# A decoder layer for 16 sequences: latent scores computed once with tokens on partitions, float32 products of the latent branch replaced by split pieces, and new orders on every engine

### What is the reference?

```python
pooled = x.reshape(B, nlat, chunk, D).mean(axis=2)        # nlat 64, chunk 4
rq = (x @ rq_w + rq_b).reshape(B, S, 4, 16).transpose(0, 2, 1, 3)
rkv = pooled @ rkv_w + rkv_b
rk, rv = jnp.split(rkv, 2, axis=-1)
...
lscores = jnp.einsum('bhsd,bhld->bhsl', rq, rk) * lscale
lscores = jnp.where(lat_allowed[None, None], lscores, NEG)
lattn = jax.nn.softmax(lscores, axis=-1)
lattn = jnp.where(lat_allowed.any(-1)[None, None, :, None], lattn, 0.0)
lat_out = jnp.einsum('bhsl,bhld->bhsd', lattn, rv)
lat_out = lat_out.transpose(0, 2, 1, 3).reshape(B, S, 64)
remote = lat_out @ rout_w + rout_b
remote_h = remote.reshape(B, S, 16, 16).transpose(0, 2, 1, 3)
gate = jax.nn.sigmoid(local @ gl_w + remote_h @ gr_w)
mixed = gate * local + (1.0 - gate) * remote_h
...
return mixed @ out_w + out_b
```

### What does the change do?

The latent scores are computed once, with tokens on partitions, from a 128-row query operand (high part above, low part below) and from keys in two pieces. VectorE takes the maxima from that bank, ScalarE takes the exponentials of the same bank, eight of them with the negated maximum as bias and the sum as a second output, GpSimd multiplies by the inverse sums, and TensorE transposes the shares. The latent output is then computed with features on partitions in four column strips, ScalarE keeps its high part and VectorE its low part, and the remote product takes two passes of split pieces, which also carry its bias; the separate transpose of the latent output and the bias product are gone. GpSimd builds the blocked keys, the layer norms use the means without a negated copy, and the bias of the attention output and of the last product is added by one product for both tiles. The maxima of the local scores go straight from SBUF into the stacks instead of by DRAM. The preparation of the weights is cut into pieces that use the PSUM banks of the probabilities and stand at several places of the first two turns. Every engine has a new order of jobs; TensorE's reaches back four turns. The difference of local and remote heads stays on VectorE.

```diff
-DENSE = (("crossq", 3), ("xT", 0), ("cross", 3), ("crossT", 3), ("remote0", 2), ("crossout", 3), ("maxT", 1),
-         ("q", 0), ("k", 0), ("remote1", 2), ("heads0", 2), ("heads1", 2), ("ctxT", 2), ("latout", 1), ("v0", 0),
-         ("latents", 0), ("mixT", 2), ("v1", 0), ("ffnT", 3), ("attn", 2), ("u", 2), ("latmaxT", 0), ("ffn", 3),
-         ("latT", 1), ("x1T", 2), ("latscores", 0))
+DENSE = (("latents", 1), ("x1T", 3), ("v1", 1), ("crossq", 3), ("latscores", 1), ("u", 3), ("cross", 3),
+         ("remote1", 2), ("latprobT", 1), ("crossT", 3), ("latout", 1), ("xT", 0), ("ffnT", 4), ("q", 0),
+         ("ctxT", 2), ("heads0", 2), ("heads1", 2), ("crossout", 3), ("maxT", 1), ("k", 0), ("ffn", 4),
+         ("mixT", 2), ("v0", 0), ("attn", 2), ("remote0", 1))
...
             @per_batch
             def move_maxima(q):
                 sp.wait_ge(read["maxT"], q.b + 1)
-                sp.dma_start(max_dram[q.p], negmaxT[:, :]).then_inc(max_out, 16)
-                sp.wait_ge(max_out, 16 * q.b + 16)
-                sp.dma_start(qs[q.p][SR:SR + 2, :, :],
-                             max_dram[q.p].rearrange("(n h) s -> n h s", n=2)).then_inc(max_in, 16)
+                for n in range(2):
+                    sp.dma_start(qs[q.p][SR + n:SR + n + 1, :, :],
+                                 negmaxT[n * H:(n + 1) * H, :]).then_inc(max_in, 16)
...
+            @per_batch
+            def latent_keys(q):
+
+                wait_apart(pool, (rk_parts, 2 * q.b + 2))
+                blocks = [LD, LH, NL]
+                pool.tensor_tensor(rk_lo[:, :], rk_sum[0:LD, :], rk_hi[0:LD, :].bitcast(F32), ALU.subtract
+                                   ).then_inc(rk_split, 1)
+                pool.tensor_tensor(rk_blocks[0][:, :, :], rk_hi[:, :].bitcast(F32).unsqueeze(1).to_broadcast([P, LH, NL]),
+                                   headrow[:, :].unsqueeze(2).to_broadcast([P, LH, NL]), ALU.mult).then_inc(rk_blocked, 1)
+                pool.wait_ge(rk_split, q.b + 1)
+                pool.tensor_tensor(rk_blocks[1][:, :, :], rk_lo[:, :].bitcast(F32).unsqueeze(1).to_broadcast(blocks),
+                                   headrow[0:LD, :].unsqueeze(2).to_broadcast(blocks), ALU.mult).then_inc(rk_blocked, 1)
+
+            @per_batch
+            def latent_shares(q):
+
+                wait_apart(pool, (latinv_ready, 2 * q.b + 2))
+                shares = latprob[:, :, :, :].rearrange("p k h l -> p (k h) l")
+                pool.tensor_tensor(shares, shares, latinv[:, :].unsqueeze(2).to_broadcast([P, NT * LH, NL]), ALU.mult
+                                   ).then_inc(latprob_ready, 1)
+
...
             @per_batch
             def latents(q):
                 src = dense("latents")
-                dve.wait_ge(done["latents"], q.b + 1)
-                dve.tensor_scalar(rk_sum[:, :], src[0:LD, S:S + NL], 1.0 / CHUNK, rkb[:, 0:1], ALU.mult, ALU.add
-                                  ).then_inc(rk_ready, 1)
-                dve.tensor_scalar(rqT[:, :], src[0:LD, 0:S], rqb[:, 0:1], None, ALU.add)
-                for half_rows in range(2):
-                    rows = slice(half_rows * NL, (half_rows + 1) * NL)
+                dve.wait_ge(rq_hi, q.b + 1)
+                dve.wait_ge(rk_parts, 2 * q.b + 2)
+                for j in range(2):
+                    rows = slice(j * NL, (j + 1) * NL)
                     rv = src[rows, S + NL:S + NL + LD].rearrange("p (n j d) -> p n j d", n=2, j=2)
-                    dve.scalar_tensor_tensor(rv_blocks[rows, :, half_rows, 0:HD], rv[:, :, half_rows, :],
-                                             1.0 / CHUNK,
-                                             rvb[rows, :].rearrange("p (n j d) -> p n j d", n=2, j=2)[:, :, half_rows, :],
-                                             ALU.mult, ALU.add)
-                dve.wait_ge(rk_ready, q.b + 1)
-                dve.tensor_tensor(rk_blocks[:, :, :], rk_sum[:, :].unsqueeze(1).to_broadcast([LD, LH, NL]),
-                                  headrow[:, :].unsqueeze(2).to_broadcast([LD, LH, NL]),
-                                  ALU.mult).then_inc(read["latents"], 1)
+                    bias = rvb[rows, :].rearrange("p (n j d) -> p n j d", n=2, j=2)
+                    ins = dve.scalar_tensor_tensor(rv_blocks[q.p][rows, :, j, :], rv[:, :, j, :], 1.0 / CHUNK,
+                                                   bias[:, :, j, :], ALU.mult, ALU.add)
+                ins.then_inc(rv_ready, 1)
+                dve.scalar_tensor_tensor(rqT[LD:P, :], src[LD:P, 0:S], rqb[LD:P, 0:1], rqT[LD:P, :].bitcast(F32),
+                                         ALU.add, ALU.subtract).then_inc(read["latents"], 1)
+
+            @per_batch
+            def latent_max(q):
+                dve.wait_ge(done["latscores"], q.b + 1)
+                dve.tensor_reduce(latmax[:, :], dense("latscores")[:, :].rearrange("p (h l) -> p h l", l=NL), AX_X,
+                                  ALU.max, negate=True).then_inc(latmax_ready, 1)
             @per_batch
             def max_unit(q, n):
-                dve.wait_ge(max_done, SU * q.b + n + 1)
-                src = max_bank[(SU * q.p + n) % 2][:, :]
-                if n == 0:
-                    dst = latmax[:, :, :].rearrange("p k h -> p (k h)")
-                    src = src.rearrange("p (h l) -> p h l", l=NL)
-                elif (n - 1) % 3 == 0:
+                dve.wait_ge(max_done, SU * q.b + n)
+                src = max_bank[n % 2][:, :]
+                if (n - 1) % 3 == 0:
                     g = (n - 1) // 3
                     dst, src = negmax[:, 0, GROUP * g:GROUP * (g + 1)], src.rearrange("p (h k) -> p h k", h=GROUP)
...
             @per_batch
             def latent_out(q):
-                src = dense("latout")[:, 0:2 * NT * 2 * VW].rearrange("p (n w) -> p n w", w=VW)
-                dve.wait_ge(done["latout"], q.b + 1)
-                dve.tensor_scalar(latsum[:, :], src[:, :, HD], TINY, None, ALU.max).then_inc(latsum_step, 1)
-                dve.wait_ge(latsum_step, 2 * q.b + 1)
-                dve.reciprocal(latinv[:, :], latsum[:, :]).then_inc(latsum_step, 1)
-                dve.wait_ge(latsum_step, 2 * q.b + 2)
-                dve.tensor_tensor(lat[q.p][:, :, :].rearrange("p k (n d) -> p (k n) d", d=HD), src[:, :, 0:HD],
-                                  latinv[:, :].unsqueeze(2).to_broadcast([P, 2 * NT * 2, HD]),
-                                  ALU.mult).then_inc(read["latout"], 1)
+                dve.wait_ge(latT_kept, q.b + 1)
+                dve.tensor_tensor(latT[LD:P, :], dense("latout")[LD:P, 0:S], latT[LD:P, :].bitcast(F32), ALU.subtract
+                                  ).then_inc(read["latout"], 1)
+
+            @per_batch
+            def latent_inverse(q):
+                dve.wait_ge(latexp_done, NT * LH * q.b + NT * LH)
+                dve.reciprocal(latinv[:, :], latsum[:, :]).then_inc(latinv_ready, 1)
+                dve.wait_ge(latinv_ready, 2 * q.b + 1)
+                dve.tensor_tensor(latinv[:, :], latinv[:, :], live[:, :], ALU.mult).then_inc(latinv_ready, 1)
...
             def moments1(q):
                 moments(norm1, y1, D, q.b, read["attn"], q.b + 1)
-                minus_mean(norm1)
                 variance(norm1)
                 variance(norm1, 1, 1.0 + EPS, EPS * EPS).then_inc(norm1.var_ready, 1)
...
-                keep("latT", latT[:, :], dense_bank[JOB["latT"] % DENSE_BANKS][:, 0:P], q.b)
+            def latents_hi(q):
+                bank = dense_bank[JOB["latents"] % DENSE_BANKS]
+                act.wait_ge(done["latents"], q.b + 1)
+                act.activation(rqT[:, :], bank[:, 0:S], ACT.Identity, bias=rqb[:, 0:1]).then_inc(rq_hi, 1)
+                for dst in (rk_sum, rk_hi):
+                    act.activation(dst[:, :], bank[:, S:S + NL], ACT.Identity, bias=rkb[:, 0:1], scale=1.0 / CHUNK
+                                   ).then_inc(rk_parts, 1)
+
+            @per_batch
+            def latent_turned(q):
+                keep("latprobT", latprobT[:, :, :], dense_bank[JOB["latprobT"] % DENSE_BANKS][:, :].rearrange(
+                    "p (n q) -> p n q", n=2), q.b)
+
+            @per_batch
+            def latent_out_hi(q):
+                bank = dense_bank[JOB["latout"] % DENSE_BANKS]
+                act.wait_ge(done["latout"], q.b + 1)
+                act.activation(latT[:, :], bank[:, 0:S], ACT.Copy).then_inc(latT_hi, 1)
+                act.activation(latT_rest[0:LD, :], bank[0:LD, 0:S], ACT.Copy).then_inc(latT_kept, 1)
...
             def latent_exp(q):
-                act.wait_ge(done["latscores"], q.b + 1)
-                act.activation(latprob[:, :, :], dense_bank[JOB["latscores"] % DENSE_BANKS][:, :].rearrange(
-                    "p (n q) -> p n q", n=2), ACT.Exp, scale=LOCAL_SCALE).then_inc(read["latscores"], 1)
+                act.wait_ge(latmax_ready, q.b + 1)
+                bank = dense_bank[JOB["latscores"] % DENSE_BANKS]
+                for n in range(NT * LH):
```

(223 more changed lines are left out.)

374 lines of the change are left out of this document (208 added, 166 removed).

### What did one profiled run look like?

One profiled execution on the slowest core, in us unless ns is written; L12 is line 12 of the kernel. 1 busy time (PEld: TensorE's weight loads), 2 busy tenths in 40 slices (PEclk: granted clock), 3 DMA queues, 4 the chain that ended last, 5 costly groups with the idle time before them and its releaser, 6 DMA issues. The chain is left out here.

```text
span 744.0 us, 15864 instructions
## 1 busy us (share of the span) xinstructions
PE 661.7 (89%) x5341; PEld 504.3 (68%) x5402; DVE 569.0 (76%) x1472; ACT 306.5 (41%) x774; POOL 333.0 (45%) x407
## 2 busy tenths in 40 slices
PE   1687699999999999999999999999999999987652
PEld 1564557677777777777777777877777777756552
DVE  4765357688888888888888889898888888785632
ACT  1100334454535353535454445444454545354220
POOL 4510325254545445463535454554545545434231
PEclk9867879899999999999999999999999999999775
DMA  7500607051424325151607070707070514210000
GB/s 176 160 25 2 195 2 210 1 170 42 152 61 140 87 89 138 58 166 36 188 16 208 5 219 1 223 0 223 1 211 13 174 36 135 78 42 30 1 27 15
DMA packets 53320, 69.85 MB, mean 94 GB/s; under 512 B 6521, under 2 KB 49920, under 8 KB 50178
## 3 DMA queue, kind: packets, MB, share of 16 engines
q1 hardware_dynamic: 49900, 68.97, 32.1%
q10 hardware_dynamic: 3382, 0.39, 0.4%
HBM read 39.72 MB, written 29.63 MB: 93 GB/s over the span
## 5 line engine op out<-in xcount | busy, mean ns | idle before, releaser
L818 DVE TENSOR_REDUCE negmax<-max_bank 128x2 f32<-128x512 f32 (+1 forms) x192 | 127.2, 683 | 32.5 <-PE max_bank L1451 18.0
L557 POOL TENSOR_SCALAR_AFFINE_SELECT wg<-wg 128x1024 f32<-128x1024 f32 x32 | 35.0, 1093 | 85.2 <-ACT wg L1070 85.2
L1070 ACT ACTIVATE wg<-prob_bank 128x512 f32<-128x512 f32 x96 | 55.7, 598 | 37.9 <-PE prob_bank L1361 26.4
L557 POOL TENSOR_SCALAR_AFFINE_SELECT wqkv_in<-wqkv_in 128x1024 f32<-128x1024 f32 x32 | 41.0, 1280 | 54.6 <-ACT wqkv_in L1070 53.2
L576 POOL TENSOR_SCALAR u_hi<-wq_in 128x512 fp32r<-128x512 f32 x16 | 9.9, 619 | 119.5 <-ACT wq_in L1095 119.5
L1070 ACT ACTIVATE wqkv_in<-prob_bank 128x512 f32<-128x512 f32 x96 | 55.6, 597 | 17.8 <-PE prob_bank L1356 12.8
L1457 PE MATMUL max_bank<-ks,qs 96*128 96x256 bf16 x256 | 51.0, 281 | 3.4 <-issue 2.4
L567 POOL TENSOR_SCALAR part<-qk_rest 128x512 bf16<-128x512 f32 x32 | 19.7, 617 | 71.7 <-issue 62.0
L1356 PE MATMUL prob_bank<-qs,ks 99*128 99x256 bf16 x256 | 44.8, 277 | 3.1 <-DMA qs<-max_dram 3.0
L774 DVE SCALAR_TENSOR_TENSOR qk_rest<-dense_bank,qkb,part 128x256 f32<-128x256 f32 x64 | 27.9, 479 | 19.3 <-ACT part L1090 19.2
L1275 PE MATMUL dense_bank<-xT_hi,wqk_hi 128*128 128x256 f32 x128 | 39.8, 311 | 2.0 <-DVE pooledT L886 2.0
(11 more groups left out here) (276 smaller groups left out, 2208.8 us busy)
## 6 DMA issues: line engine op xcount, KB each, us to landing
stack_dram<-part SPq DMA_DIRECT2D x32, 384.0 KB, 3.5
qs<-stack_dram SPq DMA_DIRECT2D x16, 768.0 KB, 6.0
ks<-stack_dram SPq DMA_DIRECT2D x16, 768.0 KB, 8.3
stack_dram<-part SPq DMA_DIRECT2D x32, 256.0 KB, 3.6
x_in<-in_x_dram SPq DMA_DIRECT2D x16, 256.0 KB, 2.7
stack_dram<-part SPq DMA_DIRECT2D x32, 128.0 KB, 3.1
x_res<-in_x_dram SPq DMA_DIRECT2D x16, 256.0 KB, 3.6
out_dram<-wtmp SPq DMA_DIRECT2D x16, 256.0 KB, 2.9
```

The costliest lines, as they stand in the source:

```text
L557: pool.affine_select(out=near, in_=near, compare_op=ALU.is_gt, fill=0.0, base=0, pattern=[[0, 2 * GROUP], [1, P]], channel_multiplier=-1). ...
L818: dve.tensor_reduce(dst, src, AX_X, ALU.max, negate=True).then_inc(max_read, 1)
L1070: act.activation(dst, src, ACT.Exp, scale=LOCAL_SCALE).then_inc(exp_done, 1)
```

### What were the times without the change?

| | |
|---|---|
| measured time, median of three runs | 747.91 us (747.56 to 751.64) |
| profiled execution: its own time, its span | 745.7 us, 744.0 us |
| TensorE busy over the span | 661.7 us, 89% |
| TensorE weight loads (they overlap the products) | 504.3 us, 68% |
| VectorE busy | 569.0 us, 76% |
| ScalarE busy | 306.5 us, 41% |
| GpSimd busy | 333.0 us, 45% |
| TensorE busy from 0 to 50 us, from 50 to 100 us | 26.1 us, 38.6 us |
| TensorE busy from 700 us to the end (44 us) | 22.3 us |
| small latent products between 300 and 600 us (lines 1520, 1478, 1474, 1466 of the latent maxima, 1509) | 4.5, 3.9, 2.7, 2.2, 2.0 us |
| bias products of the attention output and the last product between 300 and 600 us (line 1537) | 8.9 us |

### What did the forecast say?

The prediction took TensorE to bound the middle of the run. From 748 us it took 45 for lighter products, added 6 for new waits, took 10 for spread set-up and added 2 for one more stage: 701 us, range 683 to 726.

### Did it help?

Change in run time: -7.3%.

The changed kernel takes 694.06 us (692.57 to 698.03), against 749.24 us for the kernel before in the same comparison: a ratio of 0.927, with a 95% interval of 0.922 to 0.932. The forecast was 701 us, with 683 to 726 us as the range. Times here are medians of all runs, while ratios leave out runs that are more than 1.5% above the fastest of their kernel, so the two need not divide exactly.

The account below looks back on a forecast made before the run.

Parts of the forecast that it names:

- TensorE bounds the steady state: Middle of the run, 300 to 600 us: TensorE limits, busy 296.4 of 300 us, so its saving should show, 45 us.
- TensorE falls by 3.2 us a batch: Latent branch: 6.7 us a batch of float32 and small products removed, cheaper split products added; net 3.2 us, to about 34.3 us.
- A batch takes 37.5 us before: Kernel before, 300 to 600 us: the stretch was taken to hold eight batches, 37.5 us each.
- VectorE loses 1.5 us and stays under TensorE: VectorE per batch: loses block products, halved maxima and negated means, an estimated 1.5 us, staying under TensorE at about 31 us.
- New waits give back 6 us: Steady batches: 6 us of the saving lost to new waits, as VectorE is 90% busy and both engines run fixed orders.
- Spreading the set-up wins 10 us: First turns, where TensorE idles a quarter to a half of the time: spreading the set-up over them may win 10 us.
- One more stage costs 2 us at the end: End of the run: one more stage adds about 2 us.
- The feared way to slower: Latent chain through ScalarE, GpSimd and four more hand-overs makes TensorE wait 4 us a batch, about 757 us; slower given 0.07.

### Why was the prediction right, and where its steps missed?

The kernel went from 749.2 to 694.1 us (ratio 0.927, 0.922 to 0.932) where 701 us was forecast. The main cause is the one that the forecast named: TensorE has less to do in a batch (the work on one sequence). Its own time, in which each product counts only for the time by which it moves the end of TensorE's work, fell from 38.2 to 35.1 us a batch, and the steady batch from 38.7 to 36.1 us, which is 33 us over twelve batches. With only the score and remote products put back to plain float32 in the changed kernel, TensorE's time rose by 2.37 us and a batch by 2.11 us, 26 of those 33 us were gone, and the kernel took 725.3 us. The rest of the gain is a start (up to the fourth batch) that is 13 us shorter and an end (from the last batch's pooling sum) that is 5 us shorter.

The total hides two misses that go against each other. For the steady state the forecast had 45 us less 6 for new waits, 39 us over 14 batches; 14 batches of 2.6 us are 36 us. For start and end together it had 8 us; what is left of the 51 us between the traced spans is 15 us.

- **TensorE bounds the steady state.** This held, with a condition that the forecast did not see. In the kernel before with the four latent products in one pass, TensorE was 2.06 us a batch lighter and the kernel took 749.8 us all the same (ratio 0.995, 0.990 to 1.000). VectorE's gate operations, which mix local and remote heads, took up to 1.62 us beside a mask of GpSimd instead of 0.68 us, TensorE waited up to 2.1 us for their result, and its granted clock then fell to 1.2 GHz for up to 10 us. With GpSimd's masks also cut to 8 elements a row, which leaves out most of the masking, it took 729.6 us; with the masks cut alone, 746.2 us. So the lighter products pay only when TensorE need not wait for the engines behind it, and in the changed kernel it hardly does: VectorE's gate operations take 0.69 us there in every batch, and up to 600 us no instruction of GpSimd stands beside them. How much of the steady gain the new orders and VectorE's shorter list hold by themselves was not measured apart; with the plain products back in the changed kernel, 7 of the 33 us stayed.
  The page "SBUF — State Buffer" of the Trainium skill, section "SBUF: two separate sides", says that VectorE and GpSimd share a pair of SBUF ports and that whichever of them starts first holds it for the whole instruction, if VectorE's has two SBUF inputs and GpSimd's reads SBUF. The traces agree with it but for the closest starts: the mask ahead by 0.02 us gave 1.62 us for VectorE, VectorE ahead by 0.04 us gave 1.59 us for the mask instead of 1.09 us, while in one batch the mask stood 0.02 us ahead and VectorE took 0.68 us all the same.
- **TensorE falls by 3.2 us a batch.** It fell by 3.1 us, but two terms were both too large and hid each other. The forecast took group rows at face value: 6.7 us removed, where the own time of those products was 5.9 us; 3.8 us added, where it is 2.8 us. The remote product was priced at 0.295 us for each of four split products; they take 0.125 us each, because such products overlap and the row's mean is a length and not the step from one to the next. The four score products at 0.295 us came out at 0.32 us, for another reason: they alternate between 128 and 64 rows, and starts are then 0.31 us apart instead of 0.12 us.
- **A batch takes 37.5 us before.** It takes 38.7 us: 300 us were divided by eight batches, and the stretch holds 7.75. So TensorE came down to 35.1 us a batch and not to the 34.3 us forecast.
- **VectorE loses 1.5 us and stays under TensorE.** Busy time per batch fell from 33.4 us (259.0 / 300 of 38.7) to 30.9 us, so by 2.5 us. About 1.1 us of it is the same work with less of GpSimd beside it: the two normalisations of x1 went from 1.8 to 1.0 us together (one of them had taken 1.38 us, the other 0.41 us), the gated mix from 0.98 to 0.69 us. "Under TensorE" was too simple: with 0.69 us more VectorE work a batch grew by 0.33 us, and with 0.43 us less TensorE time it shrank by only 0.18 us and the kernel stayed at 694.4 us. VectorE is busy for 30.9 of 36.1 us, so it is not full either; the rest must lie in waits of the two for each other, which no run took apart.
- **New waits give back 6 us.** This held: TensorE's idle time rose from 0.48 to 1.00 us a batch, about 7 us over 14 batches.
- **Spreading the set-up wins 10 us.** With its products gathered at the end of the first turn the changed kernel took 703.4 us, 9 us more, of which 5.8 us stand in the trace up to the fourth batch. So it held within a few us.
- **One more stage costs 2 us at the end.** This missed: from the last batch's pooling sum to the end it is 127.0 us instead of 132.2 us. The five traces with the new orders have 127.0 to 129.4 us there, the five with the old ones 130.7 to 132.8 us, which points to the orders rather than to the lighter products; what in them shortens it was not tried.

The feared way to slower, 4 us a batch of new waits on the latent chain, did not come: TensorE's idle time grew by 0.5 us a batch, and ScalarE and GpSimd had room (182.6 and 203.8 us busy in 300).

### What carries over to other kernels?

Price a product by the step between starts in the view of time, not by the mean of its group, and a batch by two marks of the same instruction. A lighter bottleneck engine pays only if the engine behind it keeps pace: look at what its operations take beside GpSimd (here 0.68 or 1.62 us by a few hundredths of a microsecond of start), since a long wait can cost the clock as well: after one of 2.1 us it stood at 1.2 GHz for 10 us. When the first limit has been lowered to the second, shorter products alone buy little more: with 0.43 us a batch taken from TensorE in the changed kernel, the kernel stayed at 694.4 us.

### What did the runs show of the hardware?

Split products of 256 columns start 0.12 us apart at full clock if all use 128 rows, and 0.31 us apart where 128 and 64 rows alternate; zeros in the missing rows bring back 0.12 us. The page "TensorEngine Tiling (Array Packing)" of the Trainium skill, section "Key Properties", says that a change of tiling mode drains TensorE; these traces fit that, at about 0.19 us a change. In the view of time the weight load, which takes 0.18 to 0.19 us, then starts with its product and not one product ahead.

GpSimd's normalisations changed from adding a negated mean to subtracting the mean, and the same 128x256 operation went from 0.55 us to 1.22 us (groups of GpSimd between 300 and 600 us, before and after):

```profile
L580 POOL TENSOR_SCALAR x<-y,norm_minus,norm_inv 128x256 f32<-128x256 f32 x14 | 7.6, 555 | 0.0
```

```profile
L591 POOL TENSOR_SCALAR x<-y,norm_moments,norm_inv 128x256 f32<-128x256 f32 x18 | 21.8, 1216 | 0.0
```

All 96 normalisations of a run changed like this: they took 0.50 to 0.59 us before, and none took less than 1.00 us after, not even one with VectorE idle for three quarters of it. So the new form itself takes about twice as long; whether the subtraction or the other scalar operand does that was not tried. GpSimd's busy time rose from 150.7 to 203.8 us in 300 us, partly by this.
